# A graph network kernel: statistics of the first norm from bn_stats over four input transfers, the threshold search, mask and evaluations spread over step 1's rounds, and logits issued right behind the products with S

## What was changed

In the first norm, x comes in four transfers of four blocks, with the loads of the weights between them. bn_stats and bn_aggr on VectorE take the place of the reductions, the centring, the squares on ScalarE and the scaling; GpSimd makes the bias and scale, and ScalarE applies them with the relu, block by block. The split of h into a high and a low part is divided among the projections. In the rounds, the search of blocks 0 and 1, the mask of block 0 and the evaluations are cut in pieces and laid between the parts of the rounds, and block 0's transposes and products with A are issued before the first product with S. In step 1's loop, logits of block n+1 are issued behind the products with S instead of between the transposes of the masked block; ScalarE's evaluation 1 stands whole ahead of the copies of the transposes, and GpSimd's judge and add_back ahead of grow.

```diff
 SLACK = 1 / 16
-LN_ROWS = ((0, 8), (8, 16))
...
         def _(sp):
-            for c in range(2):
-                sp.dma_start(x_in[:, 8 * c:8 * c + 8, :],
-                             x[c * N // 2:(c + 1) * N // 2, :].rearrange("(t p) d -> p t d", p=P)).then_inc(x_loaded[c], 16)
+            def load_x(c):
+                first, last = LN_ROWS[c]
+                sp.dma_start(x_in[:, first:last, :],
+                             x[first * P:last * P, :].rearrange("(t p) d -> p t d", p=P)).then_inc(x_loaded[c], 16)
+
+            load_x(0)
             sp.dma_start(w1_in[:, :, :], w1.rearrange("(k p) a -> p k a", p=P)).then_inc(w_loaded, 16)
             sp.dma_start(w2_in[:, :], w2).then_inc(w_loaded, 16)
+            load_x(1)
             for c in range(2):
                 sp.dma_start(w33[:, :, c * DA:(c + 1) * DA], w3.rearrange("(k p) a -> p k a", p=P)).then_inc(w_loaded, 16)
+            load_x(2)
+            load_x(3)
...
             def inverse_root(n):
-                pool.wait_ge(var_set, n + 1)
+
                 first, last = LN_ROWS[n]
-                r = rstd[:, first:last]
-                pool.tensor_tensor(r, r, power[:, 0:last - first], ALU.pow).then_inc(rstd_set, 1)
-
-            inverse_root(0)
-            inverse_root(1)
+                r, m = rstd[:, first:last], mean[:, first:last]
+                pool.wait_ge(var_set, last)
+                var = moments[:, first:last, 1:2].rearrange("p t a -> p (t a)")
+                seq.settle()
+                seq.mark(pool.tensor_scalar(m, moments[:, first:last, 0:1].rearrange("p t a -> p (t a)"), -1.0, None, ALU.mult))
+                seq.step(pool.tensor_scalar(r, var, 1.0, LN_EPS, ALU.mult, ALU.add))
+                seq.step(pool.tensor_tensor(r, r, power[:, 0:last - first], ALU.pow))
+                pool.tensor_tensor(m, m, r, ALU.mult).then_inc(rstd_set, 1)
+
+            for n in range(len(LN_ROWS)):
...
             scale_y(0)
             scale_y(1)
+            scale_y(2)
             grow(1, 0)
+            scale_y(3)
             first_guess(1, 0)
-            scale_ys(0, 1)
             grow(1, 1)
-            scale_ys(1, 3)
+            scale_y(4)
+            first_guess(1, 1)
             bracket_guess(0, 0)
             grow(1, 2)
-            scale_ys(3, 6)
-            first_guess(1, 1)
+            scale_y(5)
             bracket_guess(1, 0)
-            scale_ys(6, 7)
+            scale_y(6)
             grow(1, 3)
-            scale_ys(7, 8)
             first_guess(1, 2)
+            scale_y(7)
             bracket_guess(2, 0)
+            first_guess(1, 3)
+            scale_y(8)
             bracket_guess(0, 1)
-            first_guess(1, 3)
-            scale_ys(8, 9)
+            scale_y(9)
+            bracket_guess(0, 2)
+            scale_y(10)
+            scale_y(11)
             bracket_guess(1, 1)
-            scale_ys(9, 11)
+            scale_y(12)
             judge(1, 0)
-            bracket_guess(0, 2)
-            scale_ys(11, 12)
+            scale_y(13)
+            scale_y(14)
+            bracket_guess(2, 1)
             grow(1, 4)
-            scale_ys(12, 14)
+            scale_y(15)
+            bracket_guess(1, 2)
             bracket_guess(0, 3)
             first_guess(1, 4)
-            bracket_guess(2, 1)
-            bracket_guess(1, 2)
             bracket_guess(2, 2)
             judge(1, 1)
...
+                if live(n - 3):
+                    judge(1, n - 3)
+                if live(n - 5) and n - 5 < NT - 1:
+                    add_back(n - 5)
                 if live(n):
                     grow(1, n)
-                if live(n - 3):
-                    judge(1, n - 3)
-                if live(n):
                     first_guess(1, n)
                 if live(n - 1):
                     bracket_guess(1, n - 1)
-                if live(n - 5) and n - 5 < NT - 1:
-                    add_back(n - 5)
...
+                pe.wait_ge(h_set, t + 1)
...
             def v_products(t):
+                pe.wait_ge(pre_set, 2)
...
                         y_transposes(t + 1)
-                    if t == FLAG_ROUND:
-                        turn_flags(1, 0)
                     v_products(t)
...
-            pe.wait_ge(pre_set, 2)
             v_rounds(0, 1)
             logits(1, 2)
-            v_rounds(1, 5)
+            v_rounds(1, 3)
             logits(1, 3)
-            v_rounds(5, 8)
+            v_rounds(3, 11)
             logits(1, 4)
-            v_rounds(8, 14)
+            turn_flags(1, 0)
+            v_rounds(11, 15)
             logits(1, 5)
-            v_rounds(14, NT)
-            turn_flags(1, 1)
-            for n in range(4, NT + 4):
+            v_rounds(15, 16)
+            p_transposes(1, 0, 0, None)
+            p_transposes(1, 0, 1, None)
+            ax_products(1, 0, 0)
+            p_transposes(1, 0, 2, None)
+            ax_products(1, 0, 1)
+            p_transposes(1, 0, 3, None)
+            ax_products(1, 0, 2)
+            ax_products(1, 0, 3)
+            for n in range(5, NT + 4):
                 a = n - 4
-                if a > 1:
+                if live(a):
                     turn_flags(1, a)
-                if a:
-                    sv_products(a - 1, 0)
-                    sv_products(a - 1, 1)
+                sv_products(a - 1, 0)
+                sv_products(a - 1, 1)
                 if a == NT - 1:
                     sv_products(a, 0)
                     sv_products(a, 1)
+                if live(n + 1):
+                    logits(1, n + 1)
                 p_transposes(1, a, 0, None)
                 p_transposes(1, a, 1, None)
                 ax_products(1, a, 0)
                 p_transposes(1, a, 2, None)
                 ax_products(1, a, 1)
-                if n > 4 and live(n + 1):
-                    logits(1, n + 1)
                 p_transposes(1, a, 3, None)
                 ax_products(1, a, 2)
...
-            def norm_squares(n, src, dst):
-                first, last = LN_ROWS[n]
-                act.wait_ge(centered, n + 1)
-                nc.scalar.activation(dst[:, 0:last - first, :], src[:, first:last, :], ACT.Square).then_inc(squared, 1)
-
-            norm_squares(0, x_in, squares[0])
+            def first_norm(t):
+                n = [last for _, last in LN_ROWS].index(-(-(t + 1) // 4) * 4)
+                act.wait_ge(rstd_set, n + 1)
+                nc.scalar.activation(hy[:, t, :], x_in[:, t, :], ACT.Relu, bias=mean[:, t:t + 1],
+                                     scale=rstd[:, t:t + 1]).then_inc(h_set, 1)
+
+            def split_h(first, last):
+                rows = slice(first, last)
+                act.wait_ge(h_set, last)
+                nc.scalar.copy(h_split[:, rows, 0:D], hy[:, rows, :]).then_inc(h_hi_copied, 1)
+
             act.wait_ge(w1t_made, 1)
             nc.scalar.copy(w1_t[:, :, :], ms[0:DA, 0:2 * P]).then_inc(w1t_copied, 1)
-            norm_squares(1, x_in, squares[1])
+            first_norm(0)
             act.wait_ge(w12_made, 1)
             for c in range(2):
                 last = nc.scalar.copy(w12[:, :, c * DA:(c + 1) * DA], acc[:, 0:2 * DA].rearrange("p (b a) -> p b a", b=2))
             last.then_inc(w12_copied, 1)
-            for c in range(2):
-                rows = slice(8 * c, 8 * c + 8)
-                act.wait_ge(normed, c + 1)
-                nc.scalar.activation(hy[:, rows, :], x_in[:, rows, :], ACT.Relu).then_inc(h_set, 1)
+            first_norm(1)
 
...
-            copy_xt(0)
             for t in range(NT):
-                if t + 1 < NT:
-                    copy_xt(t + 1)
-            for c in range(2):
-                rows = slice(8 * c, 8 * c + 8)
-                nc.scalar.copy(h_split[:, rows, 0:D], hy[:, rows, :]).then_inc(h_hi_copied, 1)
+                copy_xt(t)
+                if t + 2 < NT:
+                    first_norm(t + 2)
+                if t in (5, 8, 11):
+                    split_h(4 * (t // 3) - 4, 4 * (t // 3))
+            split_h(12, 16)
...
             exponentials(1, 1)
-            v_rounds(0, 1)
-            evaluate(0, 0)
-            v_rounds(1, 3)
+            copy_xu(0)
+            copy_y(1)
+            relu_sum(1, 0, 0)
+            copy_v(0)
+            copy_xu(1)
+            copy_y(2)
+            sign_sum(1, 0, 0)
+            copy_v(1)
             exponentials(1, 2)
-            v_rounds(3, 4)
-            evaluate(1, 0)
-            v_rounds(4, 5)
-            evaluate(0, 1)
-            v_rounds(5, 6)
-            evaluate(2, 0)
-            v_rounds(6, 7)
+            copy_xu(2)
+            copy_y(3)
+            relu_sum(1, 1, 0)
+            copy_v(2)
...
                     evaluate(2, n - 2)
-                if n > 5 and live(n):
+                if live(n):
                     exponentials(1, n)
-                if live(n - 1):
-                    relu_sum(1, 1, n - 1)
-                if live(a):
-                    if a < NT - 1:
-                        scale_back(a - 1)
```

(287 more changed lines are left out.)

36 lines of the change are left out of this document (17 added, 19 removed).

## The computation

```
S = S + eye;  Rf = S / rowsum(S);  Rb = S / colsum(S)[:, None]
Xf = Xb = Xa = h;  Z = 0
for s in range(2):
    logits = (Xa @ W1) @ W2 @ (Xa @ W3).T
    # nucleus of each row: the largest softmax values whose running sum reaches 0.9
    A = softmax(where(keep_top_p(logits, 0.9), logits, -inf))
    Xf = Rf @ Xf;  Xb = Rb @ Xb;  Xa = A @ Xa
    Z = Z + Xf @ U1[s] + Xb @ U2[s] + Xa @ U3[s]
Y = h + Z
out = x + (layernorm(Y) * gamma + beta)
```

## The kernel as it stood

| | |
|---|---|
| median of 3 runs | 960.98 us (960.57 to 961.88) |
| profiled execution, its own time | 962.84 us |
| span of the profile | 961.0 us |
| TensorE busy | 825.3 us (86%) |
| VectorE busy | 747.4 us (78%) |
| ScalarE busy | 557.6 us (58%) |
| GpSimd busy | 550.4 us (57%) |
| mean granted TensorE clock | 0.954 of full speed |
| TensorE busy from 528 to 540 us (rounds) | 6.33 of 12 us |
| the same from 540 to 552 us | 6.93 of 12 us, granted clock 0.62 |
| TensorE busy from 640 to 900 us (step 1's loop) | 225.32 us |
| VectorE busy in the same stretch | 224.56 us |

### Profiler output for the unedited kernel

One profiled execution on the slowest core, in us unless ns is written; L12 is line 12 of the kernel. 1 busy time (PEld: TensorE's weight loads), 2 busy tenths in 40 slices (PEclk: granted clock), 3 DMA queues, 4 the chain that ended last, 5 costly groups with the idle time before them and its releaser, 6 DMA issues. The chain is left out here.

```text
span 961.0 us, 14180 instructions
## 1 busy us (share of the span) xinstructions
PE 825.3 (86%) x4326; PEld 692.6 (72%) x4326; DVE 747.4 (78%) x1950; ACT 557.6 (58%) x761; POOL 550.4 (57%) x1407
## 2 busy tenths in 40 slices
PE   0886999999999999989968598997979888969996
PEld 0775888878888777869867477776757776757775
DVE  6668899989999898624366688889798888878963
ACT  2365565666656665336866466775747767754222
POOL 3015454556544564135787658886877888775221
PEclk9978999999999999989989799998989999988999
DMA  5039666767677764000000052122222220730311
GB/s 184 1 113 269 206 201 204 217 194 239 199 194 226 195 197 132 1 1 1 1 1 1 1 193 107 51 89 89 88 88 88 89 88 2 245 117 1 120 79 65
DMA packets 25300, 109.99 MB, mean 114 GB/s; under 512 B 2944, under 2 KB 10880, under 8 KB 19072
## 3 DMA queue, kind: packets, MB, share of 16 engines
q1 hardware_dynamic: 22912, 92.23, 26.1%
q0 software_dynamic: 2304, 16.78, 9.2%
HBM read 73.35 MB, written 35.65 MB: 113 GB/s over the span
## 5 line engine op out<-in xcount | busy, mean ns | idle before, releaser
L1015 ACT COPY pt<-trp 128x512 f32<-128x512 f32 x128 | 72.1, 587 | 141.9 <-PE trp L786 137.2
L995 ACT ACTIVATE junk<-e,tr 128x2048 fp8e4<-128x2048 f32 x64 | 128.1, 2001 | 24.8 <-POOL tr L311 22.0
L800 PE MATMUL ms<-xa,pt 128*128 128x256 f32 x512 | 126.0, 396 | 10.9 <-ACT pt L1015 10.6
L1003 ACT ACTIVATE junk<-e,tr 128x2048 fp8e4<-128x2048 f32 x64 | 128.4, 2006 | 3.5
L800 PEld LDWEIGHTS ms<-xa,pt 128*128 128x128 f32 x512 | 98.0, 199 | 27.4 <-issue 15.0
L800 PE MATMUL ms<-hy,pt 128*128 128x256 f32 x512 | 115.9, 379 | 0.8 <-ACT pt L1015 0.8
L1300 DVE MAX8 cand<-win 128x8 f32<-128x128 f32 x512 | 105.4, 279 | 2.2
L800 PEld LDWEIGHTS ms<-hy,pt 128*128 128x128 f32 x512 | 94.8, 190 | 13.4 <-issue 1.2
L786 PE MATMUL trp<-ident,e 128*128 128x128 f32 x512 | 73.9, 285 | 35.0 <-DVE p_inv L1428 33.6
L1289 DVE SCALAR_TENSOR_TENSOR win<-e,tr 128x1024 f32<-128x1024 f32 x64 | 83.0, 1297 | 23.2 <-POOL tr L311 21.9
L786 PEld LDWEIGHTS trp<-ident,e 128*128 128x128 f32 x512 | 63.3, 147 | 47.6 <-DVE p_inv L1428 38.2
(11 more groups left out here) (229 smaller groups left out, 2108.0 us busy)
## 6 DMA issues: line engine op xcount, KB each, us to landing
s_rows<-in_adj_dram SPq DMA_DIRECT2D x16, 1024.0 KB, 9.0
st_store<-st_hi SPq DMA_DIRECT2D x32, 512.0 KB, 3.2
st_store<-st_lo SPq DMA_DIRECT2D x32, 512.0 KB, 4.1
colacc<-in_adj_dram POOLq DMA_DIRECT2D x16, 1024.0 KB, 11.0
st_even<-st_store SPq DMA_DIRECT2D x8, 2048.0 KB, 7.7
st_odd<-st_store SPq DMA_DIRECT2D x8, 2048.0 KB, 8.1
x_in<-in_x_dram SPq DMA_DIRECT2D x2, 1024.0 KB, 7.1
x_again<-in_x_dram SPq DMA_DIRECT2D x1, 2048.0 KB, 11.3
```

Source lines behind the costliest of these rows:

```text
L800: last = nc.tensor.matmul(ms[:, 0:D], pt[:, j % 2, b, :], rhs[:, i, :], start=(i == 0), stop=(i == NT - 1))
L995: nc.scalar.activation(junk[:, :], e[:, k, :], ACT.Relu, bias=tr[:, k, 0:1], scale=-1.0, accum_out=gs[:, k, 0:1], saturate=False).then_inc ...
L1003: nc.scalar.activation(junk[:, :], e[:, k, :], ACT.Sign, bias=tr[:, k, 0:1], scale=-1.0, accum_out=gs[:, k, 1:2], saturate=False).then_inc ...
L1015: nc.scalar.copy(pt[:, j % 2, :, :], trp[j % 2][:, :]).then_inc(pt_copied, 1)
```

## A guess before measuring

All three stretches were taken as bounded by TensorE's waits, not its work. Head 11, rounds 8 and loop 8 make 27 us, less 2 us for the clock: 936 us, range 921 to 952 us.

## Timing with the edit

The edit saved 3.0% of the run time.

| | before | after |
|---|---|---|
| median | 961.16 us (960.57 to 961.88, 4 runs) | 932.97 us (929.26 to 933.76, 4 runs) |
| ratio, 95% interval | 1 | 0.9699 (0.9672 to 0.9726) |
| profiled execution's own time | 962.84 us | 932.75 us |
| span of the profile | 961.0 us | 931.0 us |
| mean granted TensorE clock | 0.954 | 0.957 |

The account below looks back on a forecast made before the run.

Parts of the forecast that it names:

- The head: First norm up to step 0: first projection 12 us earlier, about 17 us, of which 11 us reach the end.
- The rounds: Between the steps: cutting VectorE's work in pieces wins 8 us of TensorE's 22.5 us of waiting for y_lo.
- The clock: Whole kernel: a busier TensorE may be granted less clock, a loss of 2 us.
- The loop of step 1: Step 1: logits fall into TensorE's waits for the mask, 0.6 us in each of 13 rounds, 8 us.
- The way to the other side: Step 1's loop: add_back ahead of first_guess waits for scale_back, 2.5 us in 13 rounds, 974 us; slower had chance 0.04.

## Afterwards

### Why the prediction was right in its time and wrong in several of its terms

The forecast was 936 us, and 932.97 us were measured (ratio 0.9699, interval 0.9672 to 0.9726). The main cause: VectorE's long pieces of work no longer hold TensorE in the rounds between the steps, where 17.7 us were won in the trace, 13.6 of them by these pieces; the second is the first norm, which gave 12.4 us. Together the two stages are the 30.0 us between the spans of 961.0 and 931.0 us.

**The head: 11 us forecast, 12.4 us in the trace, 11.2 us (8 to 14) timed alone.** The mechanism held: a quarter of x to start, two short statistics instructions and a relu block by block. The sizes inside were off in both directions. The first projection started 17.3 us earlier, not 12 (29.49 to 12.18 us); VectorE's list had held seven passes of about 2.3 us ahead of the first relu, where the forecast counted five. The projections did not stay at the pace of before: from the first one to the first logits took 25.4 in place of 23.2 us, since VectorE and ScalarE now also divide h there. Of the 16.3 us at the first row maximum, 3.9 were gone at the first mask: in between, the same 188 matmuls took 41.3 in place of 38.3 us of TensorE at a granted clock of 0.72 in place of 0.78. In a later kernel with the same head, in which this clock was 0.81, 16.2 us reached the first mask.

**The rounds: 8 us forecast, 17.7 us in the trace; this term was mis-sized.** The forecast named the right wait, TensorE's 22.5 us for y_lo (the low part of a turned block, which VectorE writes), and then counted about a third of it, because "the pieces still delay rounds that were free". They hardly do: the wait fell to 2.4 us. The whole search took VectorE about 12 us at a stretch; a piece of 2.3 to 3.2 us goes into the time in which TensorE makes the next products. Put back in one piece, search and mask alone brought the wait back to 19.5 us and took 13.6 of the 17.7 us. Dividing ScalarE's evaluations was worth nothing that shows (ratio 0.9699 with them whole). The other 4 us of the term lie in the orders on the engines and were not tried alone.

**The clock: 2 us forecast as a loss; wrong in sign in the rounds.** There the low clock went with the long waits: it rose from 0.92 to 0.98 once they were gone, and TensorE's busy time for the same work fell from 92.7 to 88.9 us; with search and mask in one piece again it was back at 0.93 and 92.6 us. Behind the head it was at 0.62 in a stretch in which TensorE was busy for 19.36 of 20 us, and 3.0 us were lost. The mean of the whole run stayed (0.954, 0.957).

**The loop of step 1: 8 us forecast, 0.1 us in the trace; this step failed, in its size and for a stall that the forecast lacked.** The forecast moved the logits behind the products with S and into TensorE's waits for the mask. Where no stall disturbs it, the order is worth 3.0 to 3.3 us by single profiles: the loop took 286.8 and 287.1 us in two kernels with the old order and 283.8 us in one with the new, which had search and mask in one piece in the rounds. In the changed kernel 3.2 us of that are lost again (287.0 us): VectorE's program now stands so that the branch to a third cut in block 6 stalls for 7.1 us (1.97 and 5.15 us, where 0 and 0.38 us were before). Beside such a stall the order is worth more: with the old one put back the kernel was 6.8 us slower (ratio 0.9770, interval 0.9749 to 0.9791), and with most of each load of S left out in both, 6.1 us. Why it takes up part of a stall was not tried. That the stall belongs to the place of the code is shown: with 16 memsets and their drains added to a branch that never runs, the stall left block 6 and appeared in block 10 (1.95 and 2.83 us). All kernels that divide the search in the rounds have such a double stall in one block, and the three with VectorE's work whole have none. That is one reason why putting search and mask back in one piece cost only 4.6 us in the timed runs; another is that in its trace step 0 ended 4.7 us earlier with the same head, at a granted clock of 0.83 in place of 0.62 from 40 to 60 us. The Trainium skill, "Runtime: NRT & Kernel Launch", section "Instruction fetch mechanics", says that a taken branch whose target lies outside the two lines held for an engine makes it fetch the target's line by a DMA before it can go on; the trace agrees, with 5.15 us on the way back from the branch and an instruction packet of 8 KB inside that stall. On the queue of that packet the kernels with the double stall moved 52 packets in all, and those without moved 49. Leaving out the 2 MB load that ran at the same time shortened the way back to 3.21 us, so 1.9 us of it came from the load.

**The way to the other side came once, not in each round.** The forecast feared that GpSimd's add_back, moved ahead of first_guess, would wait 2.5 us for ScalarE's scale_back in each of 13 rounds. It waited 14.8 us in four waits between block 2's and block 13's mask, 10.3 us of them right behind the stalled mask of block 6, where scale_back itself waited for VectorE. The chain of work that ended last goes through ScalarE's 10.0 us of idle time there, scale_back and add_back, so the stall of VectorE reached GpSimd this way; what that costs was not tried alone. The three other waits are 1.3 to 1.7 us each, and in all the new order is the faster one.

The sum came out close by luck: the rounds were counted 9.7 us too low, and the loop 7.9 us too high, about 5 us by the worth of its order and 3 by the stall.

### What to carry to other kernels

When an engine's long job delays a ping-pong between others, count most of the wait as gone once the job is cut into pieces that fit beside the other engine's work: here 20 of 22.5 us of the named wait went, TensorE's idle time in the rounds fell by 14.6 us, and the clock gave 3.8 us more. What mattered was the pieces on the engine that releases the critical one, and not those on ScalarE. Compare two traces by marks that both have, stage by stage: a stage whose length did not change can still hold two changes of 3 us that cancel. In a kernel with branches that depend on data, look for "issue" stalls behind them before a reordering is judged, since an edit that moves the code can make or remove several microseconds of them: 16 unused memsets took 6.8 us off one block's mask and put 4.6 us on another's.

### What the runs showed of the hardware that was not expected

- A branch to code away from the straight program cost VectorE 1.3 to 1.8 us on the way in at most blocks (2.6 us once), 3.6 to 3.8 us at block 12 in every kernel, and about 0.4 us back when it went well. In the changed kernel one such branch cost 1.61, 1.97 and 5.15 us. Which block pays depends on where the branch stands, and where it wasn't cheap the price back was 2.8 to 3.2 us without a 2 MB load ahead of it and 5.15 and 5.87 us with one.
- bn_stats of four blocks of 128x256 took 1.40 us of VectorE and bn_aggr of the four 0.36 us. The reduction, centring and scaling that they replaced took 2.28 us or more each for eight blocks.
- The same head gave its first mask at three times, and they go by TensorE's granted clock from 40 to 60 us: 86.85 to 86.98 us in three kernels with 0.61 or 0.62, 85.61 us in one with 0.67, and 83.06 to 83.47 us in four with 0.83. What decides between them was not found.
